# Second attention of a two-layer kernel: three PSUM banks for its tiles, maxima per bank, spreads of 128 rows

## The diff under test

1. **Banks.** The first pass writes a ring of three banks (0, 1, 2), one query block of 128 rows in each, in place of two pairs of banks (0, 1 and 2, 3). A semaphore tells of each bank, and VectorE takes one maximum for each bank (128x512) in place of one for both (128x1024). The tiles rotate through three banks (4, 5, 3) in place of two.
2. **Spreads.** The high part stands in rows 0 to 63 and the middle part in rows 64 to 127 of one stack, as `w_qkv2` holds the channels of units 0 and 1 twice; the low part stands in a second tensor. A spread is two matmuls in place of three.
3. **Units 2 and 3.** Their keys and queries come from a fourth projection (`KQ_BANK`, 512 columns), which ScalarE copies to `rows_kq` and GpSimd splits into three parts in five 128x512 operations ahead of the first split of maxima. The stores to scratch follow these parts. The base of the residual sum on GpSimd moves behind the third split of maxima.
4. **First down-projection.** It waits for `s_tilt`, two VectorE operations ahead of the finished weights (`s_weight`).
5. Filling matmuls ahead of the spreads fall from six to two.

```diff
+        stack_q, low_q, stack_k, low_k, parts_kq = within(U3, (OWN,), (OWN,), (S,), (S,), (PARTS, S), dt=BF16)
+        rows_kq, rest_kq = within(ex, (S,), (S,))
...
+        PASS_BANKS, PROB_BANKS = (0, 1, 2), (4, 5, 3)
+        TILE_BANKS, MAX_BANK, CTX_BANK, KQ_BANK = (4, 5), 7, 6, 1
...
+            for n in range(PARTS):
+                sp.wait_ge(s_parts_kq, n + 1)
+                sp.dma_start(k_scratch[SPREAD:, n].rearrange("g d j t -> g (d j) t"), parts_kq[0:HALF, n, :]).then_inc(s_k_stored, 16)
+                sp.dma_start(q_scratch[SPREAD:, :, n].rearrange("g d j t -> (g d) j t"),
+                             parts_kq[HALF:P, n, 0:OWN]).then_inc(s_q_stored, 16)
...
+            pool.wait_ge(s_kq, 1)
+            nc.gpsimd.tensor_tensor(parts_kq[:, 0, :], rows_kq[:], ones[:].to_broadcast([P, S]), ALU.mult).then_inc(s_parts_kq, 1)
+            pool.wait_ge(s_parts_kq, 1)
+            then(nc.gpsimd.tensor_tensor(rest_kq[:], rows_kq[:], parts_kq[:, 0, :], ALU.subtract))
+            nc.gpsimd.tensor_tensor(parts_kq[:, 1, :], rest_kq[:], ones[:].to_broadcast([P, S]), ALU.mult).then_inc(s_parts_kq, 1)
+            pool.wait_ge(s_parts_kq, 2)
+            nc.gpsimd.tensor_tensor(parts_kq[:, 2, :], rest_kq[:], parts_kq[:, 1, :], ALU.subtract).then_inc(s_parts_kq, 1)
...
-                pool.wait_ge(s_max, 2 * p + 2)
+                pool.wait_ge(s_max, NQ * (2 * p + 2))
...
             for p in range(PAIRS):
                 split_max(p)
+                if p == 2:
+                    base()
...
+            nc.tensor.matmul(ps[:, KQ_BANK, :], w_qkv2[:, 3 * E:], xnT[:], start=True, stop=True).then_inc(s_k_ps, 1)
...
-                if u >= 2:
-                    pe.wait_ge(s_max, u - 1)
+                if u == 0:
+                    pe.wait_ge(s_kq, 1)
                 for q in range(NQ):
-                    mm = nc.tensor.matmul(ps[:, 2 * (u % 2) + q, :], Qs[:, g, j, q * P:(q + 1) * P], Ks[:, g, j, :],
-                                          start=True, stop=True)
-                mm.then_inc(s_pass1, 1)
+                    i = NQ * u + q
+                    if i >= len(PASS_BANKS):
+                        pe.wait_ge(s_max, i - len(PASS_BANKS) + 1)
+                    nc.tensor.matmul(ps[:, PASS_BANKS[i % len(PASS_BANKS)], :], Qs[:, g, j, q * P:(q + 1) * P], Ks[:, g, j, :],
+                                     start=True, stop=True).then_inc(s_pass1, 1)
...
-                elif n >= 2:
-                    pe.wait_ge(s_prob2, n - 1)
+                elif n >= len(PROB_BANKS):
+                    pe.wait_ge(s_prob2, n - len(PROB_BANKS) + 1)
...
+            def spread(out, g, kind, j, n, stack, low):
+                if n == HIGH:
+                    return nc.tensor.matmul(out, row_of_b[:, g, kind, j, HIGH, :], stack, start=True, stop=False)
+                return nc.tensor.matmul(out, row_of_b[:, g, kind, j, LOW, :], low, start=False, stop=True)
...
                 if x == 0:
-                    pe.wait_ge(s_weight, 1)
+                    pe.wait_ge(s_tilt, 1)
...
+            nc.scalar.activation(stack_k[HALF:P], rest_k[HALF:P], ACT.Copy).then_inc(s_mid_k, 1)
+            act.wait_ge(s_k_ps, 2)
+            nc.scalar.activation(rows_kq[:], ps[:, KQ_BANK, :], ACT.Identity, bias=l("bias_kq2")).then_inc(s_kq, 1)
...
-                dve.wait_ge(s_pass1, u + 1)
-                nc.vector.tensor_reduce(neg_max[:, p % 2, j * NQ:(j + 1) * NQ], ps[:, 2 * (u % 2):2 * (u % 2) + 2, :], AX,
-                                        ALU.max, negate=True).then_inc(s_max, 1)
+                for q in range(NQ):
+                    i = NQ * u + q
+                    dve.wait_ge(s_pass1, i + 1)
+                    nc.vector.tensor_reduce(neg_max[:, p % 2, j * NQ + q:j * NQ + q + 1], ps[:, PASS_BANKS[i % len(PASS_BANKS)], :],
+                                            AX, ALU.max, negate=True).then_inc(s_max, 1)
...
-            then(nc.vector.tensor_tensor(left[:], left[:], wide(best[:]), ALU.mult))
+            nc.vector.tensor_tensor(left[:], left[:], wide(best[:]), ALU.mult).then_inc(s_tilt, 1)
+            dve.wait_ge(s_tilt, 1)
```

More of the change, by code:

```diff
@@ L52 @@
 PARTS = 3
+STACKED = 2
 K_ROWS = PARTS * PARTS * MD
@@ L92 @@
 LATE, N_LATE = columns(("bias_out", E), ("bias_v2", E), ("bias_o", E), ("ln1_w", 1), ("ln1_b", 1), ("bias_q2", 1),
-                       ("bias_k2", 1), ("ln2_w", 1), ("ln2_b", 1), ("b1", N_EXP * FF_BLK), ("order", N_EXP),
+                       ("bias_k2", 1), ("bias_kq2", 1), ("ln2_w", 1), ("ln2_b", 1), ("b1", N_EXP * FF_BLK), ("order", N_EXP),
                        ("w_gate", N_EXP), ("fold", P), ("bias_v", E))
@@ L172, in two_layers @@
         Vblk = sb("Vblk", [P, NT, ROWS_Y, QD, COLS_X])
-        (row_of,) = within(Vblk, (SPREAD, HPU * PARTS * K_ROWS))
-        (row_of_b,) = within(Vblk, (SPREAD, 2, HPU, PARTS, K_ROWS), dt=BF16)
+        (row_of,) = within(Vblk, (SPREAD, HPU * STACKED * K_ROWS))
+        (row_of_b,) = within(Vblk, (SPREAD, 2, HPU, STACKED, K_ROWS), dt=BF16)
         Qblk = sb("Qblk", [P, QH, NT, P])
@@ L231, in two_layers @@
         s_y0, s_stats, s_var1, s_rstd1, s_rstd2, s_xn, s_ln = sems("s_y0 s_stats s_var1 s_rstd1 s_rstd2 s_xn s_ln")
[L232 to L235, removed]
+        (s_xnT_ps, s_xnT, s_const2, s_k_ps, s_q_ps, s_v2_ps, s_hi_k, s_hi_q, s_mid_k, s_lo_k, s_mid_q, s_lo_q,
+         s_k_stored, s_q_stored, s_clear, s_v2) = sems(
+            """s_xnT_ps s_xnT s_const2 s_k_ps s_q_ps s_v2_ps s_hi_k s_hi_q s_mid_k s_lo_k s_mid_q s_lo_q
+            s_k_stored s_q_stored s_clear s_v2""")
         s_load = {g: sem(f"s_load_{g}") for g in range(SPREAD, UNITS)}
-        s_keys_ps, s_keys, s_queries_ps, s_queries, s_queries_late, s_rest_k = sems(
-            "s_keys_ps s_keys s_queries_ps s_queries s_queries_late s_rest_k")
+        s_keys_ps, s_keys, s_queries_ps, s_queries, s_queries_late, s_rest_k, s_kq, s_parts_kq = sems(
+            "s_keys_ps s_keys s_queries_ps s_queries s_queries_late s_rest_k s_kq s_parts_kq")
         s_keys1_ps, s_keys1, s_queries1_ps, s_queries1 = sems("s_keys1_ps s_keys1 s_queries1_ps s_queries1")
@@ L375, in _ @@
             sp.wait_ge(s_r, 1)
-            sp.dma_start(b2[:], a["b2"].unsqueeze(0).to_broadcast([P, N_EXP, E])).then_inc(d_b2, 16)
+            sp.dma_start(b2[:], a["b2"].unsqueeze(0).to_broadcast([P, N_EXP, E])).then_inc(d_w2[1], 16)
             experts(0)
@@ L389, in _ @@
             sp.wait_ge(s_row_clear, 1)
[L390 to L407, removed]
+            for half, g in product(range(STACKED), range(SPREAD)):
+                at = HALF * half + MD * HPU * g
+                sp.dma_start(row_of[at:at + MD * HPU, g, :], a["row_of"][half]).then_inc(d_spread, 16)
+            for n in range(PARTS):
[3 more added lines that the diff above has]
+                             parts_kq[HALF:P, n, 0:OWN]).then_inc(s_q_stored, 16)
             sp.wait_ge(s_clear, 1)
@@ L506, in _ @@
             pool.wait_ge(d_weights, 6 * 16)
-            nc.gpsimd.tensor_scalar(w_qkv2[:, 0:E], w_qkv2[:, 0:E], MD ** -0.5, None, ALU.mult).then_inc(s_q_scaled, 1)
-            nc.gpsimd.tensor_scalar(bias_q2[:], l("bias_q2"), MD ** -0.5, None, ALU.mult).then_inc(s_q_scaled, 1)
-            nc.gpsimd.tensor_scalar(ident_b[:], ident[:], 1.0, None, ALU.mult).then_inc(s_identb, 1)
+            nc.gpsimd.tensor_scalar(w_qkv2[:, 0:E], w_qkv2[:, 0:E], MD ** -0.5, None, ALU.mult).then_inc(s_const2, 1)
+            nc.gpsimd.tensor_scalar(bias_q2[:], l("bias_q2"), MD ** -0.5, None, ALU.mult).then_inc(s_const2, 1)
+            nc.gpsimd.tensor_scalar(w_qkv2[:, 4 * E - HALF:], w_qkv2[:, 4 * E - HALF:], MD ** -0.5, None, ALU.mult).then_inc(s_const2, 1)
+            pool.wait_ge(s_const2, 3)
+            nc.gpsimd.tensor_scalar(l("bias_kq2")[HALF:P], l("bias_kq2")[HALF:P], MD ** -0.5, None, ALU.mult).then_inc(s_const2, 1)
+            pool.wait_ge(s_const2, 4)
+            nc.gpsimd.tensor_scalar(ident_b[:], ident[:], 1.0, None, ALU.mult).then_inc(s_const2, 1)
             pool.wait_ge(s_sgn, 2 * len(AV_PIECES))
@@ L518, in _, with base @@
             nc.gpsimd.memset(v_b[:, :, :, MD:MD + 1], 1.0).then_inc(s_clear, 1)
[L520 to L526, removed]
+            pool.wait_ge(s_kq, 1)
[5 more added lines that the diff above has]
+            nc.gpsimd.tensor_tensor(parts_kq[:, 2, :], rest_kq[:], parts_kq[:, 1, :], ALU.subtract).then_inc(s_parts_kq, 1)
+            def base():
+                pool.wait_ge(s_rstd1, 1)
+                for q in range(NQ):
+                    ins = nc.gpsimd.tensor_scalar(x1[:, q, :], y0[:, q, :], moments[:, q, 0:1], rstd[:, q:q + 1], ALU.subtract,
+                                                  ALU.mult)
+                then(ins)
+                nc.gpsimd.tensor_tensor(h[:], x1[:], l("bias_o").unsqueeze(1).to_broadcast([P, NQ, E]),
+                                        ALU.add).then_inc(s_hbase, 1)
             def split_max(p):
                 m, parts = neg_max[:, p % 2, :], max_parts[:, p % 2]
```

(74 more changed lines are left out.)

25 lines of the change are left out of this document (11 added, 14 removed).

## The program it belongs to

```python
x = L0_attn_query                                  # (4, 512, 128)
x = layernorm(x + quantum_attention(x))            # 8 heads, complex states, 4 circuits
def attention(x, w_qkv, b_qkv, w_o, b_o):          # 16 heads of 8
    q, k, v = split(x @ w_qkv + b_qkv)
    probs = softmax(einsum('bqhd,bkhd->bhqk', q, k) / sqrt(8))
    return (probs @ v) @ w_o + b_o
h = x + attention(layer_norm(x), ...)
y = h + moe_ff(layer_norm(h))                      # 8 experts, top 2, 128 -> 512 -> 128, gelu
x = layernorm(x + y)
```

## Where the time went without the edit

| | us |
|---|---|
| times of the kernel before | 148.42, 149.95 and 587.86 |
| median | 149.95 |
| the profiled execution's own time | 148.17 |
| its span, slowest core | 146.6 |
| spans of the 8 cores | 145.4 to 146.6 |

### Its profile

How to read it: one execution, slowest core, us unless ns; L and a number is a source line. 1 busy time by engine, 2 the same in 40 slices (tenths; PEclk the granted TensorE clock), 3 DMA queues, 4 the chain that set the end, 5 groups by cost and what they waited for, 6 DMA issues and landing times.

```text
span 146.6 us, 4594 instructions; the slowest of 8 cores (145.4 to 146.6 us)
## 1 busy us (share of the span) xinstructions
PE 123.8 (84%) x1623; PEld 82.5 (56%) x1623; DVE 82.8 (56%) x214; ACT 85.3 (58%) x180; POOL 47.0 (32%) x79
## 2 busy tenths in 40 slices
PE   5996688888676499999998999998977799999980
PEld 5573554647524467365553344433345599999970
DVE  1668878692377862647684677772144643333363
ACT  4066699781453661753688777789417905444450
POOL 7250767476992028296222211311001000000000
PEclk9999999999568557999999999999999999999998
DMA  3870999142000002004167910000000000000001
GB/s 110 198 175 10 258 223 259 16 64 49 5 0 4 4 2 65 0 6 125 36 166 238 338 76 0 4 0 0 4 0 2 0 0 7 0 0 0 0 4 38
DMA packets 8848, 9.13 MB, mean 62 GB/s; under 512 B 4762, under 2 KB 7450, under 8 KB 8314
## 3 DMA queue, kind: packets, MB, share of 16 engines
q1 hardware_dynamic: 8682, 8.77, 22.7%
q10 hardware_dynamic: 144, 0.06, 0.2%
HBM read 7.85 MB, written 0.98 MB: 60 GB/s over the span
## 4 chain that ended last, share of the span: by engine, by line
PE 60%; ACT 16%; DVE 12%; issue 9%; DVEq 1%; ACTq 0%
PE ps L998 9%; PE ps L981 7%; PE ps L827 6%; PE ps L812 5%; PE ps L785 5%; PE ps L550 5%; PE ps L587 3%; PE ps L871 2%; ACT probs L1223 2%; ACT ex L1114 2%; PE ps L733 2%; PE ps L849 2%; PE ps L685 2%; PE ps L700 1%; ACT M L1060 1%
## 5 line engine op out<-in xcount | busy, mean ns | idle before, releaser
L1530 DVE TENSOR_REDUCE neg_max<-ps 128x2 f32<-128x1024 f32 x16 | 19.3, 1223 | 7.1 <-PE ps L785 7.1
L1223 ACT ACTIVATE probs<-ps 128x512 f32<-128x512 f32 x32 | 18.4, 596 | 3.8 <-PE ps L812 3.0
L1251 ACT ACTIVATE Z<-ps,late_sb 128x256 f32<-128x256 f32 x32 | 13.3, 471 | 12.5 <-PE ps L981 12.3
L998 PE MATMUL ps<-w_sb,Z 128*128 128x128 f32 x128 | 15.5, 276 | 1.1 <-ACT Z L1251 1.1
L998 PEld LDWEIGHTS ps<-w_sb,Z 128*128 128x128 f32 x128 | 15.3, 192 | 1.7 <-issue 1.4
L981 PE MATMUL ps<-M,w_sb 128*128 128x256 f32 x64 | 15.0, 381 | 0.0
L1619 DVE SCALAR_TENSOR_TENSOR sq<-ps,weight,sq 128x128 f32<-128x128 f32 x16 | 5.6, 351 | 15.1 <-PE ps L998 15.1
L550 PE MATMUL ps<-idle 128*128 128x512 bf16 x41 | 13.8, 472 | 0.0
L812 PE MATMUL ps<-Qs,states 128*128 128x256 bf16 x64 | 11.8, 274 | 0.9 <-ACT Qs L1211 0.3
L981 PEld LDWEIGHTS ps<-M,w_sb 128*128 128x128 f32 x64 | 11.6, 190 | 1.3
L827 PE MATMUL ps<-probs,Qblk 128*32 128x256 f32 x128 | 10.0, 389 | 0.0
(11 more groups left out here) (222 smaller groups left out, 244.6 us busy)
## 6 DMA issues: line engine op xcount, KB each, us to landing
w_sb<-w SPq DMA_DIRECT2D x4, 1024.0 KB, 10.9
states<-k_scratch SPq DMA_DIRECT2D x2, 288.0 KB
b_sb<-b SPq DMA_DIRECT2D x1, 512.0 KB, 4.8
k_scratch<-U SPq DMA_DIRECT2D x3, 128.0 KB
late_sb<-late SPq DMA_DIRECT2D x1, 347.0 KB, 6.5
Qs<-q_scratch SPq DMA_DIRECT2D x2, 144.0 KB
xT_sb<-xT SPq DMA_DIRECT2D x1, 256.0 KB, 3.0
x<-x_rows SPq DMA_DIRECT2D x1, 256.0 KB, 3.8
```

Of the source, the lines that this page charges most:

```text
L998: mm = nc.tensor.matmul(ps[:, down_banks(x)[q], 0:P], hidden[:, x % 2, f, q * P:(q + 1) * P], w2[:, x, f, :], start=f == 0, stop=f == FF_B ...
L1223: nc.scalar.activation(probs[:, g % 2, k, j:j + 2, :].rearrange("p j t -> p (j t)"), ps[:, TILE_BANKS[k % 2], :], ACT.Exp).then_inc(s_prob ...
L1251: nc.scalar.activation(hidden[:, x % 2, f, :], ps[:, bank, c:c + OWN], ACT.Gelu_apprx_tanh, bias=late[:, n:n + 1]).then_inc(s_gelu, 1)
L1530: nc.vector.tensor_reduce(neg_max[:, p % 2, j * NQ:(j + 1) * NQ], ps[:, 2 * (u % 2):2 * (u % 2) + 2, :], AX, ALU.max, negate=True).then_in ...
```

## Measured

Slower: a run takes 0.58% more time than it did.

The changed kernel takes 149.99 us, the kernel before 149.09 us (medians of 23 runs each). The ratio is 1.0058, with a 95% interval of 1.0036 to 1.0080: about 0.9 us slower, clear of noise and within 2%.

The account below looks back on a forecast made before the run. It took TensorE to set the pace in the second attention, other work counting only where TensorE's next instruction waits. Terms summed to +0.8 us on a middle of 149.2 us, yet it predicted 149.8 us, range 147.6 to 151.6.

Parts of the forecast that it names:

- The main cause: Loop, second scores matmul of a head waits for the previous head's first maximum: 0.9 us in two units, +1.8 us.
- The figure: Whole kernel: predicted time 149.8 us, from a middle of 149.2 us before the change.
- The sum: Whole kernel: -0.7 + 0.6 + 1.8 - 0.5 - 0.4 = +0.8 us.
- GpSimd's delay: Before the first split of maxima: five 128x512 operations at 1.04 us each delay the transposes of the maxima, +0.6 us.
- The spreads' saving: Second unit's three key spreads: one matmul less in each, 0.27 us apiece, 0.7 us saved in all.
- The slower case: Third unit's key loads arrive after its first scores need them, near 83 us: 153.3 us; chance of over 2% slower 0.08.
- The sooner wait: First down-projection waits for the value of 116.39 us rather than the one of 116.95 us: -0.5 us.
- Finer maxima and the third tile bank: Maxima that start after one bank, and the third bank for the exponentials: -0.4 us together.

## Looking back

### Why the prediction was right on the stall, and wrong in its figure and on GpSimd

**The main cause, right.** The forecast was that the ring of three banks makes the second scores matmul of a unit's fourth head wait for the first maximum of the third head, which VectorE begins only after the normalisation: 0.9 us, in two units. The changed kernel shows these waits at 1.0 us each, and the stretch of the loop that holds them (from the first transposes of the context back to tokens up to those of the output projection) grew from 19.48 to 21.48 us on every core. With the banks alone put into the kernel before, it took 149.61 us against 148.08 us (+1.1%). With a ring of four in the changed kernel, 147.33 us (-0.6% against before). With the ring of three kept and one VectorE step moved ahead of the normalisation, 146.89 us (-0.9%), and that stretch took 19.18 us. The cause of the slowdown is the ring together with VectorE's order.

The Trainium skill, "Perfetto Trace Analysis", section "Matmuls", says that independent groups of matmuls should rotate through PSUM banks, so that their evacuation overlaps the next matmuls. For the tiles a third bank is worth at most the 0.4 us between the stretch of the loop with two tile banks (19.58 us) and with three (19.18 us, with VectorE's step moved too), which fits and does not isolate it. For the first pass the runs show what it depends on: the distance in the ring against the reader's position in its own order, 2.0 us here.

**The figure, wrong.** The sum came to +0.8 us, and the base was put at 149.2 us (measured later: 149.09). That makes 150.0 us, and 149.99 was measured. The prediction wrote 149.8 us. This does not follow from its own sum, and stands below the median of 149.95 us that was known of the kernel before, so that the figure alone reads as no slowdown at all. The step that failed is this last addition: a sum that says slower by half a per cent has to be carried to the time and said as such. That the sum itself came so near is in part luck. Up to the first context it has -0.7 + 0.6 = -0.1 us, and -0.46 us was measured; for the stretch of the loop 1.8 - 0.4 = +1.4 us, and it was +2.0 us; for the first down-projection -0.5 us, and it was -0.6 us; and 0.3 us were gained behind the output projection that it did not have.

**GpSimd's delay, mis-sized.** The forecast counted five operations of 128x512 at 1.04 us ahead of the first split of maxima and charged 0.6 us. The diff has four. They ran from 66.05 to 71.26 us on core 2, at 1.43, 1.15, 1.04 and 1.15 us. VectorE ended the maxima that the split needs at 71.24 us there, so GpSimd was free just as they came. The first transposes of the maxima came 11.07 to 11.28 us after the projection of the keys, and 11.17 to 11.34 us before: no delay, where 0.6 us was put down. That the earlier spreads save nothing ahead of these transposes was forecast too, and holds; but the first scores themselves came some 0.3 us later (6.71 to 6.92 us after the projection, 6.49 to 6.67 us before), so it isn't GpSimd alone that takes it.

**The spreads' saving, a little too high.** Forecast 0.7 us. Without the ring of three the first context came 0.6 us sooner after the projection (20.26 to 19.68 us, means of the cores), in the changed kernel 0.46 us. The forecast took a third of the 0.81 us of three matmuls for one of them; two such matmuls start 0.22 us apart, so that one less in each of three spreads is 0.65 us.

**The slower case, half right.** The case named for a slowdown of over 2% was that the later stores make the loads of unit 2 arrive late. They are issued 4 us later. The wait does occur, on six of 32 cores in the profiles of the four kernels with these later loads, for 0.3 to 2.2 us; as each run is timed by its slowest core, a wait on one core can be enough, and in two of these four profiles a waiting core was the slowest. The new spreads and the split, without ring and sooner wait, came out equal to before (ratio 0.9999), and 0.3% faster than before once the DMA queue held back this core's later transfers until unit 2's had landed, the guard (0.9967). Without that guard the middle one of the eight cores was 0.7 us faster than before, but the slowest stood 1.36 us above it on average, and 0.65 us before; with the guard 0.88 us. The later issue alone, in the kernel before, cost 0.2% and made no core wait in its profiled execution. So the loads of unit 2 likely took back 0.3 to 0.7 us of what the spreads and maxima gained, a cost that the sum had at nothing, and were nowhere near the 153.3 us given for this case. How the other cores' traffic takes part was not tried.

**The sooner wait, right.** Forecast 0.5 us; the first down-projection came 0.6 us nearer to the first up-projection, and undoing it alone cost 0.57 us (147.90 against 147.33 us; 4.68 against 4.11 us between the two projections). The profile before had named a gelu as what ended this wait, but the four gelus that this down-projection needs were done by 115.5 us on core 0, and it began at 117.38 us; the weights of the gate, done at 117.13 us, were the releaser, as the 0.57 us show.

**Finer maxima and the third tile bank, a little too high.** Forecast 0.4 us together. The stretch of the loop took 19.48 us before, 19.58 us with finer maxima, four banks for the first pass and two for the tiles, and 19.18 us with finer maxima, three banks for each and the moved step: 0.3 us gained in all. No gain of the finer maxima shows in the loop, and the 0.4 us between the last two may be of the third tile bank or of VectorE's order; this was not told apart. Maxima of one bank take 684 ns where those of two took 1223: 20.2 us of VectorE and not 19.3.

**Do the parts add up?** Only roughly. +1.6 us for the banks alone, 0 for spreads, split and their late loads, and -0.6 us for the sooner wait make +1.0 us, and +0.9 us was measured. But both of the first two kernels have the finer maxima, and with them the 0.3 us gained behind the output projection, which the sum so counts twice; counted once it is +1.3 us. The changed kernel was timed where the kernel before took 149.09 us, its parts where that took 148.0 to 148.1 us. The 0.4 us left over stay open.

### What to carry to other kernels

When banks are taken from a ring, write down for each producer step which release it waits for, and then look where that release stands in the consumer's own order: with three banks in place of four the distance shrank by one matmul, and a short, unrelated step (a reciprocal and a product, 0.5 us) that waits for the producer itself came to lie in between. Moving one consumer step cured it, at least as well as a fourth bank did (ratios 0.9911 and 0.9936, with intervals that overlap). A transfer moved later has to be judged on the slowest of all cores in many executions, not on one trace: six of 32 cores waited, the middle core gained 0.7 us, and the time of the slowest did not change.

### What the runs showed of the hardware

Between the first statistics and their aggregation after the output projection, VectorE stood still for 0.45 to 0.46 us on every core of the kernel before, as on core 5:

```profile
107.44 0.30 DVE L1569 BATCH_NORM_STATS2 stats<-ps 128x6 f32<-128x128 f32 x1 [0.58 <-PE ps L959]
...
108.20 0.18 DVE L1570 BATCH_NORM_AGGREGATE moments<-stats 128x2 f32<-128x6 f32 x1 [0.46 <-DVE stats L1569]
```

and on no core of the changed one, as on core 5:

```profile
108.61 0.30 DVE L1588 BATCH_NORM_STATS2 stats<-ps 128x6 f32<-128x128 f32 x1 [0.58 <-PE ps L973]
...
109.01 0.18 DVE L1589 BATCH_NORM_AGGREGATE moments<-stats 128x2 f32<-128x6 f32 x1
```

The stretch around it, from the output projection's transposes to the first up-projection, is 5.40 us on all cores of the two kernels with 16 maxima, and 5.05 to 5.13 us in those with 32, the one with the banks alone included. So 0.3 us were gained by nothing that the change did there. What holds VectorE at that place was not tried.

The first of GpSimd's four operations took 1.43 us, the third, of the same kind, 1.04 us, on all eight cores of the changed kernel. The first overlapped a VectorE subtraction of two SBUF tensors (65.90 to 66.58 us on core 2), the third only maxima that read PSUM. The Trainium skill, "GPSIMD Engine Reference", section "1. Specifications", has GpSimd's SBUF interface shared with VectorE, with contention where VectorE has two SBUF inputs; the two durations agree with that, though no run isolated it.

The two loads of unit 2 (288 KB and 144 KB, both written to DRAM a few us before) took from 5.6 us, with nothing behind them in the queue, to over 9 us on the core that waited 2.2 us (issued at 75.83 us, scores at 85.02 us).
